# A time line of 100 steps: every phase gets a new beginning, period and offset

**Profile.** How to read it: one execution, slowest core, us unless ns; L and a number is a source line. 1 busy time by engine, 2 the same in 40 slices (tenths; PEclk the granted TensorE clock), 3 DMA queues, 4 the chain that set the end, 5 groups by cost and what they waited for, 6 DMA issues and landing times.

```text
span 3018.2 us, 51620 instructions
## 1 busy us (share of the span) xinstructions
PE 2281.2 (76%) x18248; PEld 1664.4 (55%) x18248; DVE 1663.9 (55%) x4552; ACT 1457.0 (48%) x3110; POOL 950.8 (32%) x1509
## 2 busy tenths in 40 slices
PE   3945467688778876987789877888688778846866
PEld 1424247356656565666656665657566666524734
DVE  6820325365647583757366744757365736574643
ACT  3821112344446443645456544645364546445765
POOL 0000000203533172316332453227231633164253
PEclk9997778899889998999899988898799989957765
DMA  3056746673556436752576356634675257501200
GB/s 125 1 201 150 191 140 176 147 218 109 140 142 183 135 117 132 211 173 71 126 200 179 109 137 152 178 117 130 140 203 159 77 125 223 167 1 32 67 17 17
DMA packets 318427, 401.11 MB, mean 133 GB/s; under 512 B 242318, under 2 KB 283548, under 8 KB 288796
## 3 DMA queue, kind: packets, MB, share of 16 engines
q1 hardware_dynamic: 318172, 397.81, 48.3%
HBM read 322.22 MB, written 75.50 MB: 132 GB/s over the span
## 4 chain that ended last, share of the span: by engine, by line
PE 42%; DMA 15%; DVE 15%; issue 11%; POOL 8%; ACT 6%; SPq 3%; POOLq 0%; DVEq 0%; ACTq 0%
PE bank L922 8%; PE bank L943 6%; DMA bands<-arena 5%; DVE arena L1615 5%; PE bank L1033 3%; PE bank L1023 3%; DMA arena<-x_in 3%; POOL second_ln_scale L809 2%; DMA arena<-scores_hat 2%; POOL arena L826 2%; DVE gn_stats L1489 2%; PE bank L903 2%; PE bank L1012 2%; ACT arena L1257 2%; PE bank L875 2%
## 5 line engine op out<-in xcount | busy, mean ns | idle before, releaser
L922 PE MATMUL bank<-arena 128*98 128x168 f16 x5040 | 455.5, 253 | 119.8 <-issue 74.4
L922 PEld LDWEIGHTS bank<-arena 128*98 128x98 f16 x5040 | 431.8, 136 | 149.4 <-issue 143.2
L943 PE MATMUL bank<-arena 128*32 128x224 f32 (+1 forms) x3264 | 362.4, 489 | 85.6 <-DMA arena<-bands 85.6
L826 POOL CAST arena<-arena 128x512 fp8e5<-128x512 f16 x336 | 280.5, 848 | 425.6 <-DVE arena L1707 422.3
L1338 ACT ACTIVATE arena<-bank 128x512 f16<-128x512 f32 x336 | 195.7, 594 | 277.3 <-DVE arena L1707 154.3
L943 PEld LDWEIGHTS bank<-arena 128*32 128x32 f32 x3264 | 172.7, 128 | 264.8 <-issue 251.0
L1257 ACT ACTIVATE arena<-arena,second_ln_shift,second_ln_scale 128x96 fp8e5<-128x96 f32 (+1 forms) x672 | 257.4, 457 | 30.3 <-POOL second_ln_shift L813 30.2
L1615 DVE SCALAR_TENSOR_TENSOR arena<-arena,taps 96x3136 f32<-96x3136 f32 x72 | 252.5, 3506 | 0.5
L784 POOL TENSOR_TENSOR arena<-arena,inv 112x294 f32<-112x294 f32 x112 | 89.7, 800 | 467.5 <-DVE inv L1568 467.5
L809 POOL TENSOR_TENSOR second_ln_scale<-second_ln_scale,kept 128x4 f32<-128x4 f32 x168 | 204.8, 1219 | 14.0
L808 POOL TENSOR_SCALAR second_ln_scale<-second_ln_mean_var 128x4 f32<-128x4 f32 x168 | 82.0, 488 | 377.6 <-DVE second_ln_mean_var L1640 372.6
(11 more groups left out here) (197 smaller groups left out, 4856.3 us busy)
## 6 DMA issues: line engine op xcount, KB each, us to landing
arena<-bands SPq DMA_DIRECT2D x112, 1344.0 KB, 6.1
arena<-taps_hat SPq DMA_DIRECT2D x80, 1029.0 KB, 5.0
scratch<-arena SPq DMA_DIRECT2D x224, 96.0 KB, 2.2
arena<-x_in SPq DMA_DIRECT2D x16, 1176.0 KB, 14.5
scores_hat<-arena SPq DMA_DIRECT2D x80, 192.9 KB
arena<-dft_x_in SPq DMA_DIRECT2D x56, 196.0 KB, 6.2
arena<-idft_x_in SPq DMA_DIRECT2D x56, 196.0 KB, 5.3
arena<-scratch SPq DMA_DIRECT2D x8, 1344.0 KB, 8.8
```

What stands on the lines that cost most here:

```text
L826: eng.tensor_copy(HQ[q % 2][:, m, :], Z16[j % 2], saturate=False).then_inc(up_done, 1)
L922: mm = eng.matmul(bank[0:2 * TAPS, 168 * i:168 * i + 168], WF[n % 2][:, low, i, ky, :], q[g % 2][:, at, :, ky:ky + H], start=(ky == 0 and ...
L943: mm = eng.matmul(bank[32 * h:32 * h + 32, 112 * i:112 * (i + n)], VT[:, PB * u + w - 1, 32 * h:32 * h + 32], BAND[u % 2][:, at:at + (n - ...
```

**Old kernel.**

| what | us or share |
|---|---|
| median of 3 runs (lowest, highest) | 2993.69 (2986.61, 2999.02) |
| profiled execution, its time | 3020.09 |
| its span | 3018.2 |
| TensorE busy | 2281.2 (76%) |
| VectorE busy | 1663.9 (55%) |
| ScalarE busy | 1457.0 (48%) |
| GpSimd busy | 950.8 (32%) |
| chain that ended last | PE 42%, DMA 15%, DVE 15%, issue 11%, POOL 8% |
| granted clock of TensorE, mean | 0.866 |

**Task.**

```python
x = x + conv_attention(group_norm(x))   # 7x7 windows: scores by a 7x7 convolution of q and k, softmax over 49 taps, values
x = x + dynamic_depthwise(group_norm(x))            # 3x3 taps from a small MLP on the pooled image
t = tokens(x)                                       # (8, 3136, 96)
t = t + fft_attention(layer_norm(t))                # Linear, BN, ReLU, FFT over tokens, complex scale, ReLU, IFFT, Linear, BN
t = t + ffn(layer_norm(t))                          # 96 -> 384 -> 96, operands rounded to 5 exponent and 2 mantissa bits
t = t + linear_attention(layer_norm(t))             # 6 heads, no softmax
t = t + ffn(layer_norm(t))
```

**Modification.** All numbers of the time line are new; no instruction and no semaphore is. The period goes from 304.1 to 304.4. Cut to the phases and to the steps at the start, at the borders of the samples and around the returned scores:

```diff
-SAMPLE = 304.1
+SAMPLE = 304.4
 PHASES = dict(
-    v=(11.0, 3.60),
-    project=(47.7, 1.08),
-    scores=(55.8, 3.06),
-    chunk=(63.8, 8.70),
-    project2=(83.7, 8.52),
-    back0=(131.1, 0.00),
-    back1=(145.1, 0.00),
-    back2=(150.4, 0.00),
-    unit=(160.2, 9.84),
-    proj=(205.0, 19.46),
-    next=(165.0, 0.00),
-    l1=(342.7, 4.11),
+    v=(25.7, 3.38),
+    project=(57.5, 1.24),
+    scores=(64.9, 2.93),
+    chunk=(72.3, 8.43),
+    project2=(89.0, 7.34),
+    back0=(135.1, 0.00),
+    back1=(143.5, 0.00),
+    back2=(167.5, 0.00),
+    unit=(169.4, 9.86),
+    proj=(218.8, 19.67),
+    next=(206.1, 0.00),
+    l1=(351.2, 3.55),
...
-    taps9=(369.0, 5.00),
-    xtr=(413.0, 5.76),
-    token=(434.1, 9.62),
-    column=(519.3, 0.62),
-    k=(530.0, 6.89),
+    taps9=(389.7, 4.55),
+    xtr=(430.8, 5.19),
+    token=(442.3, 9.54),
+    column=(536.2, 0.76),
+    k=(539.8, 6.89),
...
-    hat=(5.0, 0.90),
-    back_r=(150.0, 0.00),
+    hat=(-40.0, 0.92),
+    back_r=(180.7, 0.00),
 )
 STEPS = dict(
-    v=[("v", -1.01, range(8))],
-    v_out=[("v", 1.54, range(8))],
+    v=[("v", -0.78, range(8))],
+    v_out=[("v", 1.69, range(8))],
...
-    scores=[("scores", -0.94, range(30))],
-    scores_out=[("chunk", 2.64, range(10))],
-    scores_store=[("chunk", 4.77, range(10))],
-    scores_return=[("back0", -9.79, [0]), ("back1", 0.01, [1]), ("back2", 0.29, [2])],
+    scores=[("scores", -1.70, range(30))],
+    scores_out=[("chunk", 3.34, range(10))],
+    scores_store=[("chunk", 4.26, range(10))],
+    scores_return=[("back0", -8.66, [0]), ("back1", 5.16, [1]), ("back2", -6.10, [2])],
     row_idft=[("unit", -2.82, range(14))],
...
-    values=[("unit", 28.88, range(14))],
+    values=[("unit", 28.16, range(14))],
...
-    image_load=[("next", 6.69, [0])],
-    gn0_stats=[("next", 13.90, [0])],
+    image_load=[("next", -3.26, [0])],
+    gn0_stats=[("next", 8.28, [0])],
...
-    first_read=[("l1", 93.25, [0])],
+    first_read=[("l1", 86.94, [0])],
...
-    taps_load=[("v", 0.37, range(2)), ("chunk", -1.79, range(2, 10))],
-    taps_dft=[("hat", 0.00, range(49))],
-    taps_high=[("hat", 0.20, range(49))],
-    taps_low=[("hat", 0.40, range(49))],
+    taps_load=[("v", 0.15, range(2)), ("chunk", 0.29, range(2, 10))],
+    taps_dft=[("hat", -10.20, range(49))],
+    taps_high=[("hat", 7.73, range(49))],
+    taps_low=[("hat", 0.80, range(49))],
 )
```

More of the change, by code:

```diff
@@ L109, in k_range @@
     return KG * g, min(KG, K1 - KG * g)
-SAMPLE = 304.1
+SAMPLE = 304.4
 PHASES = dict(
-    v=(11.0, 3.60),
-    project=(47.7, 1.08),
-    scores=(55.8, 3.06),
-    chunk=(63.8, 8.70),
-    project2=(83.7, 8.52),
-    back0=(131.1, 0.00),
-    back1=(145.1, 0.00),
-    back2=(150.4, 0.00),
-    unit=(160.2, 9.84),
-    proj=(205.0, 19.46),
-    next=(165.0, 0.00),
-    l1=(342.7, 4.11),
-    l1b=(366.7, 0.00),
-    taps9=(369.0, 5.00),
-    xtr=(413.0, 5.76),
-    token=(434.1, 9.62),
-    column=(519.3, 0.62),
-    k=(530.0, 6.89),
[L132 to L142, removed]
-    hat=(5.0, 0.90),
-    back_r=(150.0, 0.00),
+    v=(25.7, 3.38),
[10 more added lines that the diff above has]
+    l1=(351.2, 3.55),
+    l1b=(378.3, 0.00),
+    taps9=(389.7, 4.55),
[3 more added lines that the diff above has]
+    k=(539.8, 6.89),
+    k2=(534.8, 7.20),
+    turn=(627.0, 5.76),
+    ff2=(635.0, 11.10),
+    norm3=(683.9, 11.79),
+    gram=(764.3, 4.68),
+    chain=(771.5, 3.44),
+    chain2=(774.5, 3.43),
+    att=(784.5, 11.30),
+    ff3=(795.5, 11.32),
+    out=(910.0, 5.63),
+    store=(978.2, 0.00),
+    hat=(-40.0, 0.92),
+    back_r=(180.7, 0.00),
@@ L159 @@
-    scores=[("scores", -0.94, range(30))],
-    scores_out=[("chunk", 2.64, range(10))],
-    scores_store=[("chunk", 4.77, range(10))],
-    scores_return=[("back0", -9.79, [0]), ("back1", 0.01, [1]), ("back2", 0.29, [2])],
-    row_idft=[("unit", -2.82, range(14))],
[L164 to L169, removed]
@@ L170 @@
-    values=[("unit", 28.88, range(14))],
-    values_out=[("unit", 30.23, range(14))],
-    proj=[("proj", -1.30, range(7))],
-    proj_out=[("proj", 0.97, range(7))],
-    xn_zero=[("next", -13.29, [0])],
-    image_load=[("next", 6.69, [0])],
-    gn0_stats=[("next", 13.90, [0])],
[L177 to L193, removed]
-    first_read=[("l1", 93.25, [0])],
-    mlp=[("l1", 22.19, [0]), ("l1b", 4.92, [1])],
-    mlp_out=[("l1", 24.28, [0]), ("l1b", 2.00, [1])],
@@ L197 @@
[L197 to L202, removed]
+    v=[("v", -0.78, range(8))],
+    v_out=[("v", 1.69, range(8))],
+    turn_x=[("v", 1.49, range(7))],
+    turn_out=[("v", 3.27, range(7))],
+    row_dft=[("v", 5.08, range(7))],
+    row_dft_out=[("v", 9.39, range(7))],
@@ new lines @@
+    qk_zero=[("v", 29.30, [0])],
+    first_residual=[("back_r", -0.22, [0])],
+    project=[("project", -1.57, range(6)), ("project2", -1.25, range(6, 12))],
+    project_high=[("project", 0.47, range(6)), ("project2", -0.10, range(6, 12))],
+    project_low=[("project", 0.73, range(6)), ("project2", 2.23, range(6, 12))],
+    scores=[("scores", -1.70, range(30))],
+    scores_out=[("chunk", 3.34, range(10))],
+    scores_store=[("chunk", 4.26, range(10))],
+    scores_return=[("back0", -8.66, [0]), ("back1", 5.16, [1]), ("back2", -6.10, [2])],
@@ new lines @@
+    row_idft=[("unit", -2.82, range(14))],
+    shift=[("unit", -1.79, range(14))],
+    exp=[("unit", 2.21, range(14))],
+    sums=[("unit", 3.32, range(14))],
+    divide=[("unit", 2.87, range(14))],
+    probs_store=[("unit", 14.22, range(14))],
+    band_load=[("unit", 16.98, range(14))],
+    values=[("unit", 28.16, range(14))],
+    values_out=[("unit", 33.77, range(14))],
+    proj=[("proj", -1.30, range(7))],
+    proj_out=[("proj", 1.44, range(7))],
+    xn_zero=[("next", -25.10, [0])],
@@ new lines @@
+    image_load=[("next", -3.26, [0])],
+    gn0_stats=[("next", 8.28, [0])],
+    gn0_mean=[("next", 26.08, [0])],
+    gn0_mean_out=[("next", 23.39, [0])],
+    gn0_var=[("next", 36.66, [0])],
+    gn0_var_out=[("next", 34.17, [0])],
+    gn0_root=[("next", 41.99, [0])],
+    gn0_scale=[("next", 42.38, [0])],
+    next_image=[("next", 50.29, [0])],
+    xd_zero=[("l1", 20.97, [0])],
+    gn1_stats=[("l1", -8.62, [0])],
+    gn1_mean=[("l1", -0.72, [0])],
+    gn1_mean_out=[("l1", 4.26, [0])],
@@ new lines @@
+    gn1_var=[("l1", 11.17, [0])],
+    gn1_var_out=[("l1", 20.88, [0])],
+    gn1_root=[("l1", 19.99, [0])],
+    image=[("l1", 23.80, [0])],
+    mlp_exp=[("l1", 22.51, [0])],
+    mlp_hidden=[("l1", 29.51, [0])],
+    first_read=[("l1", 86.94, [0])],
+    mlp=[("l1", 23.38, [0]), ("l1b", 4.50, [1])],
+    mlp_out=[("l1", 24.13, [0]), ("l1b", 5.11, [1])],
+    dx_load=[("l1", 5.95, range(2)), ("k2", 10.73, range(2, 8))],
+    idx_load=[("l1", 22.54, range(2)), ("k2", 24.43, range(2, 8))],
+    tap=[("taps9", 4.76, range(9))],
@@ L203 @@
+    xtr=[("xtr", 0.28, range(2))],
+    tokens=[("token", 2.59, range(7))],
+    tokens_out=[("token", 2.38, range(7))],
     stats=[
-        ("token", 2.10, [(0, g) for g in range(7)]),
-        ("ff2", 0.00, [(1, g) for g in range(7)]),
-        ("norm3", -2.50, [(2, g) for g in range(7)]),
+        ("token", 1.74, [(0, g) for g in range(7)]),
+        ("ff2", -1.36, [(1, g) for g in range(7)]),
+        ("norm3", -3.65, [(2, g) for g in range(7)]),
         ("ff3", -0.43, [(3, g) for g in range(7)]),
@@ L211 @@
         ("ff2", 0.56, [(1, g) for g in range(7)]),
-        ("norm3", -1.66, [(2, g) for g in range(7)]),
+        ("norm3", -1.38, [(2, g) for g in range(7)]),
         ("ff3", 0.95, [(3, g) for g in range(7)]),
@@ L217 @@
         ("ff2", 8.53, [(1, g) for g in range(7)]),
-        ("norm3", 7.96, [(2, g) for g in range(7)]),
-        ("ff3", 9.09, [(3, g) for g in range(7)]),
-    ],
[L221 to L244, removed]
-    up=[
-        ("ff2", 12.78, [(0, g, 0) for g in range(7)]),
-        ("ff2", 15.16, [(0, g, 1) for g in range(7)]),
+        ("norm3", 8.87, [(2, g) for g in range(7)]),
@@ new lines @@
+        ("ff3", 7.77, [(3, g) for g in range(7)]),
+    ],
+    xt2=[("token", 13.17, range(7))],
+    xt2_out=[("token", 12.00, range(7))],
+    hidden=[("token", 16.22, range(7))],
+    hidden_out=[("token", 15.31, range(7))],
+    dft_y=[("token", 17.00, range(7))],
+    dft_y_out=[("token", 18.61, range(7))],
+    row_store=[("token", 25.63, range(7))],
+    column_load=[("column", -7.09, range(2))],
+    dft_x=[("k", -0.70, range(8))],
+    linear=[("k", 0.67, range(8))],
+    relus=[("k", 3.11, range(8))],
@@ new lines @@
+    mix=[("k", 7.65, range(8))],
+    mix_out=[("k", 9.21, range(8))],
+    idft_x=[("k", 11.99, range(8))],
+    idft_x_out=[("k", 12.80, range(8))],
+    turn=[("turn", -2.83, range(7))],
+    turned=[("turn", 0.86, range(7))],
+    idft_y=[("turn", 2.44, range(7))],
+    idft_y_out=[("turn", 5.77, range(7))],
+    ff_xt=[("ff2", 9.83, [(0, g) for g in range(7)]), ("ff3", 11.46, [(1, g) for g in range(7)])],
```

(50 more changed lines are left out.)

**After the run.** Faster: a run takes 2.6% less time than it did.

| | before | after |
|---|---|---|
| median, us (lowest, highest; 4 runs each) | 2992.4 (2986.6, 2999.0) | 2915.2 (2911.4, 2918.1) |
| ratio, 95% interval | | 0.9741 [0.9717, 0.9764] |
| profiled execution, its span, us | 3018.2 | 2913.8 |
| TensorE busy, us | 2281.2 | 2232.1 |
| granted clock of TensorE, mean | 0.866 | 0.872 |

The change is worth 77 us. The profiled execution of before was itself 28 us longer than that kernel's median (3020.1 against 2992.4), so sums are taken from the medians and the two traces are read for places, not for the total.

What follows compares the result with a forecast made beforehand. TensorE was taken as the fullest engine (76% of the span), with queue waits as what can be won: 2994 less 15 (start-up) less 32 (4.5 us over 7 periods) gives 2947 us, range 2890 to 3010.

Steps and rivals of the forecast that it cites:

- The waits of TensorE's and VectorE's queues: Whole kernel: the change can win only the time in which TensorE's queue, or VectorE's, stands at a wait.
- Start-up, taps ahead: Start of sample 0: all 49 tap steps go first, first scores near 190 us instead of 207.55, about 15 us won.
- Next image: Steady state: VectorE stood 6.4 us for the next image; load to statistics goes from 7.2 to 11.5 us.
- First pixel values: Steady state: VectorE stood 5.9 us there for the previous sample's last values; slack goes from -0.3 to 6 us.
- Return of the scores: Steady state: TensorE stood 6.3 us there; the change puts about 4 us more work ahead of that wait.
- The sum: Whole kernel: 2994 - 15 - 32 = 2947 us, range 2890 to 3010; faster by over 0.5% given 0.74.
- The way to the other side: First scores 15 us later, new middle-phase waits of 3 us a sample (21 us): 3030 us; slower given 0.16.

**Why the time came out 77 us lower, and where the prediction missed.**

The main cause that the runs show by itself is one transfer, the load of the next sample's image. Before, VectorE came to the first group norm's statistics and stood there for the load (48.1 us in seven samples). As VectorE takes its steps in order, the hidden-layer eviction behind the statistics came late too, and TensorE then stood up to 11.5 us a sample at the transform along y, 56.7 us in all. The kernel before with the taps ahead took 2982.7 us (ratio to the kernel before on the same chip 0.9925); with this one load 4.3 us earlier on the time line besides, it took 2935.0 us (0.9772). That is 48 us less, 46 by the ratios, and TensorE's wait at the transform along y fell from 56.9 to 17.1 us. The second cause is the start: the taps ahead alone gave 20 us. Together the two edits give 68 of the change's 77 us (taken by the ratios, 2.3% of the 2.6%).

The load is enough for most of the gain, but it is not needed for it. The new order with only its load put back late took 2937.4 us (0.9782), about the time of the old order with taps and load moved. So the rest of the new order wins nearly as much by another road, and the two do not add: in it the load is worth 22 us by the medians and 12 by the ratios. What that other road is was not found.

Point by point:

- **The waits of TensorE's and VectorE's queues are what the change can win: right in part.** In the two traces the spans differ by 104.4 us. TensorE's idle time makes up 55.3 of them and its busy time 49.1 (from 2281.2 to 2232.1 us for the same 18248 matmuls), while the mean granted clock rose from 0.866 to 0.872. The prediction had nothing for busy time. The traced execution of before was a long one, and no run tells how much of the fall is cause and how much is effect of the shorter waits.
- **Start-up, taps ahead, 15 us: right in mechanism, a little small.** The taps were forecast to end near 151 us and ended at 151.0. The first scores were forecast near 190 us and came at 185.6: the pixel-value and row-transform steps that were moved behind the taps are nowhere on the chain, which goes through the 23.74 us transfer of the saving. With the taps alone the kernel was 20 us shorter (2982.7 against 3002.8), and nothing was given back.
- **Next image, wait of 6.4 us a sample: right, and the term that was mis-sized.** The prediction put three waits together at 13 us a sample (its own figures, 4, 6.4 and 5.9, add to 16.3), counted a third, 4.5 us, and so 32 us over seven periods. This load alone was worth 48 us, 6.8 a period. What the forecast left out is that VectorE's wait was passed on: of TensorE's 9.47 us at the transform along y in the period shown, 2.96 were left once the load was early.
- **First pixel values, 5.9 us a sample: wrong.** With that phase alone 5 us later the kernel took 2985.4 us against 2982.7 without, ratio 0.9928 against 0.9925. The wait stayed, 44.4 us for 47.6, only with another releaser: the slack on the time line was real, but the step needs the matmul that was moved with it.
- **Return of the scores, 4 us a sample: wrong in size.** TensorE stood 60.0 us there before and 55.8 after, 0.5 us a sample.
- **The sum, 2947 us: the measured 2915.2 is within its range, 32 us below.** The start was 5 us short and the steady part about 25 us short. The steady part was made up of one term that was far too small and two that should have been near nothing, and it left out what the rest of the new order brings; that the sum came as near as it did is in part luck.
- **The way to the other side, new waits of 3 us a sample where steps moved against one another: the waits came, the loss did not.** TensorE's wait for the bands of probabilities grew from 85.6 to 123.1 us and the one for the loads of the taps from 32.0 to 81.1, together more than the 21 us that the prediction gave them, but its other waits shrank by more. The order is also close to much worse ones. With the token half of the change 3 us earlier and nothing else touched, the kernel took 3017.0 us (ratio 1.0021), and the whole gain was gone; with the image half new and the old token half 11 us later it was 2% slower than before. So 3 us of shift between the halves cost 102 us, 15 for each of seven periods.

The Trainium skill says in "Trainium Architecture — The Big Picture", section "What this means for kernel authors", that the engines are independent and that a matmul on TensorE doesn't block a copy on VectorE unless a semaphore is put between them. The trace agrees, and shows how far such a semaphore reaches: a DMA held VectorE, and VectorE's later step held TensorE for 9.47 us. The Trainium skill says in "DMA: Bandwidth & Descriptors", section "Anatomy of one DMA — SWDGE (gpsimd) path", that the DMA engines do not wait on semaphores and that such a wait happens on the issuing sequencer ahead of the dispatch. The trace shows the same of SyncE's queue, which issues the loads here: it stood 13.3 us at a store of probabilities for GpSimd, and the image's load behind it went out only after that. Placed 4.3 us earlier, the load passed this store and a row store and went out 22.6 us ahead of its reader instead of 11.7.

What stays open: the last part of the gain, and what the rest of the new order does. The change is 20 us below the kernel with taps and load alone (2915.2 against 2935.0), but the ratios, 0.9741 [0.9717, 0.9764] and 0.9772 [0.9732, 0.9812], overlap. The rest of the new order is worth about 45 us where the load is late (2982.7 to 2937.4; 43 by the ratios, whose intervals do not overlap) and at most 20 where it is early. Which exchanges do that was not taken apart. The row stores are not among them: with their offset alone put back the kernel took 2916.0 us.

**What to carry to other kernels.**

When many steps are reordered at once, look first for a transfer whose reader sits in an in-order queue ahead of work that another engine needs, and follow the wait one engine on: here a load behind one waiting store held VectorE, and VectorE held TensorE. Do not take the size of a wait for its worth. The same load's wait was worth 48 us in one order, and 12 to 22 us in another, where it took the place of a different wait. A wait between two steps that move together (a matmul and its eviction) is not won by moving both, and a wait that vanishes from the rows proves nothing until a run with that edit alone is shorter. Test a tuned order of two interleaved streams as a whole, since half of it, or all of it 3 us out of step, can be worse than the old one.

**What the runs showed that was not expected.**

A shift of 3 us between the two halves, in a period of about 311 us, moved the time by 102 us (2915.2 to 3017.0), a third of a period, with the same work on every engine; half of that was TensorE's busy time. A load 4.3 us earlier on the time line went out 17 us earlier against the moment at which VectorE came to it (22.6 us ahead instead of 5.3), since a place in a queue moves by whole steps and the step that it passed was one that waited. And the largest wait of TensorE before, 105.0 us at the turned fp8 tokens, could be cut to 38.2 us with a gain of only 11 us (2992.1 against 3002.8).
